# Feed-forward stage of a two-layer kernel: GpSimd's subtractions wait for VectorE's results

## The chip, the cores and the metric

The kernel runs on one core of one Trainium2 chip. The metric is the device time of one execution in microseconds (us), as the median of several runs. The engines are named PE (TensorE, matrix products), DVE (VectorE), ACT (ScalarE), POOL (GpSimd) and SP (SyncE, which here issues the DMAs). They run side by side, each through its own list of instructions in order, and wait for each other through semaphores, which are counters that one engine raises and another waits on.

## What is computed

Two transformer layers run over 1024 tokens of width 512. Each layer normalises its input, and adds an attention branch and a feed-forward branch to it. The stage that matters here is the feed-forward branch of the second layer, whose weights are made on the chip from two tensors each:

```python
def _binary_diff_weight(w, base):
    d = w - base
    coeff = jnp.mean(jnp.abs(d))
    return base + coeff * jnp.sign(d)
W1, W3, W2 = ...                       # each from (w, mean_w), 1792 x 512
gate = jnp.einsum('bsh,ih->bsi', hidden_states, W1)
up = jnp.einsum('bsh,ih->bsi', hidden_states, W3)
h = jax.nn.silu(gate) * up
return jnp.einsum('bsi,hi->bsh', h, W2)
```

The coefficients are ready long before this stage. The tokens are two batches of 512.

## The kernel before

The program is one block with a hand-written instruction list for each engine. Its stages follow one another: a first norm with a small feed-forward branch, a linear attention over 32 heads, a second norm, a softmax attention over 32 heads, and at the end (`binary_swiglu`, the last 9% of the time) the feed-forward stage of this change. Every product of float32 matrices is made as three matmuls of a high part and a low part (`mm3`, lines 87 to 89): so each operand X is stored as X_hi (a rounded copy, made by ACT) and X_lo = X - X_hi (made by DVE or POOL).

The 1792 inner columns are 14 blocks of 128, worked through in 7 pairs t = 0 to 6. Pair 0 is interleaved with the end of the attention, pairs 1 to 5 (on PE 1 to 6) are hardware loops. A pair has two blocks p = 0, 1. The names below are those of the functions, with (t, p) behind them:

- POOL `subtract_base(t, p)` (line 1481) makes d = w - base of a block's gate and up weights in place, 128x1024. It waits for the load alone. `difference2(t)` (line 1554) does the same for the pair's output weights. `low2(t)` (line 1558) makes the low part of the finished output weights, and waits for ACT's high part.
- ACT `sign(t, p)` takes the sign of d. DVE `weights(t, p)` (line 1638) makes wf = sign x coeff + base in two instructions of 128x512. ACT `high(t, p)` makes wf_hi, DVE `low(t, p)` (line 1649) makes wf_lo. `sign2`, `output_weights` and `high2` do the same for the output weights.
- PE `up(t, u)` for u = 0 to 3 (block u // 2, batch u % 2) makes gate and up for one block and one batch, 24 matmuls. PE `output(t, b)` adds the finished products of the pair before, 24 matmuls, behind `up(t, 0)` and `up(t, 1)`. So a pair is 144 matmuls.
- ACT `gate` takes silu of the gate half. DVE `product(t, u)` (line 1661) multiplies it by the up half into hid, reading one operand from PSUM. ACT `product_high` makes gf_hi, DVE `product_low` (line 1666) makes gf_lo. DVE `add_out(t, b)` (line 1645) adds four PSUM banks to the residual.

What sets the order around the change: DVE's list in a pair is weights(t, 1), product and product_low(t, 0), low(t, 1), add_out(t, 0), output_weights(t), product and product_low(t, 1), add_out(t, 1), **weights(t+1, 0), product(t, 2), product_low(t, 2), low(t+1, 0)**, product and product_low(t, 3). PE's `up(t+1, 0)`, the first work of the next pair, waits for low(t+1, 0) by the semaphore `wf_lo_done` (`w_lo_done` in the code). PE's output(t, 1) waits for the last add_out(t, 0).

The three semaphores that the change uses existed already. `wf_done` counts DVE's wf instructions, four per pair, so 4t + 2 means that weights(t, 0) is finished. `w_lo_done` counts low, so 2t + 1 means that low(t, 0) is finished. `hid_done` counts products, so 4t + 1 means that product(t, 0) is finished.

SP loads a block's w and base when weights of the pair before has read that buffer.

Of the kernel before, what the change touches and what calls it, by code (L numbers as in the profile page):

```python
# [1478 lines left out]
def subtract_base(nc, m, pool, t, p):  # L1479
    pool.wait_ge(m.f_loaded[p], 32 * t + 32)  # L1480
    nc.gpsimd.tensor_tensor(m.f_raw[p], m.f_raw[p], m.f_base[p], ALU.subtract).then_inc(m.f_d_done, 1)


def binary_swiglu(nc, m, sem, soft, fw_in, fm_in, out):
# [24 lines left out]
    wf_done = sem("wf_done")  # L1509
    w_hi_done = sem("wf_hi_done")  # L1510
    w_lo_done = sem("wf_lo_done")
# [7 lines left out]
    hid_done = sem("hid_done")  # L1519
# [6 lines left out]
    FP = IT // 2  # L1526
# [24 lines left out]
    def gpsimd(pool):  # L1551
        def difference2(t):
            pool.wait_ge(o_loaded, 64 * t + 64)
            nc.gpsimd.tensor_tensor(raw2, raw2, base2, ALU.subtract).then_inc(d2_done, 1)

        def low2(t):
            pool.wait_ge(o_hi_done, t + 1)
            nc.gpsimd.tensor_tensor(o_lo[:], wf2[:], o_hi[:].bitcast(f32), ALU.subtract).then_inc(o_lo_done, 1)

        difference2(0)  # L1560
        subtract_base(nc, m, pool, 1, 0)
        pool.wait_ge(soft.out_done, 8 * PAIRS)
        low2(0)
        with pool.Fori(1, FP - 1) as t:
            subtract_base(nc, m, pool, t, 1)
            difference2(t)
            subtract_base(nc, m, pool, t + 1, 0)
            low2(t)
        subtract_base(nc, m, pool, FP - 1, 1)
        difference2(FP - 1)  # L1570
        low2(FP - 1)

    def scalar(act):
        def sign(tp, p):
# [123 lines left out]
    def tensor(pe):  # L1698
# [39 lines left out]
        return h  # L1738

    return sync, gpsimd, scalar, vector, tensor, bank  # L1740


# [450 lines left out]
```

## Time and profile before

| | us |
|---|---|
| median of 3 runs | 2695.68 (2695.21 to 2695.75) |
| the profiled execution | 2693.86 |
| its span, first to last instruction | 2692.0 |
| PE busy | 2664.1 (99%) |
| DVE busy | 1751.5 (65%) |
| ACT busy | 1754.0 (65%) |
| POOL busy | 651.3 (24%) |
| feed-forward loop, from one pair to the next | 33.9 |

The profile is one execution. Each instruction has a start and a duration, and where its engine sat idle before it, the event that ended the idle time. Matmuls are pipelined: their durations overlap, so PE's rate is read from the distance of the starts. A duration on DVE or POOL includes time in which the instruction was issued but held. The median is 1.8 us above the profiled execution.

### The profile page before, as it was taken

The page shows a single profiled execution, that of the slowest core. Times are in us where ns is not written, and L with a number is a line of the kernel's source. Part 1 is how long each engine was busy: PE and PEld are TensorE (multiplying, and loading weights), DVE is VectorE, ACT ScalarE, POOL GpSimd, SP SyncE. Part 2 cuts the span into 40 slices and gives each one's busy share as a digit, 9 for nine tenths or more (in the row PEclk, how much of TensorE's full clock was granted, in tenths as well). Part 3 has the DMA queues.
Part 4 walks back from the last instruction along what each step waited for, and adds up shares of the span by engine and source line. Part 5 has one row for each costly group of instructions (what it writes and reads, how often), then busy time and mean ns, then how long its engine had stood idle before and what let it go on. Part 6 is the DMA issues. An engine that isn't in the chain of part 4 may idle for free.

```text
span 2692.0 us, 41324 instructions
## 1 busy us (share of the span) xinstructions
PE 2664.1 (99%) x14090; PEld 2289.9 (85%) x14090; DVE 1751.5 (65%) x2672; ACT 1754.0 (65%) x2621; POOL 651.3 (24%) x399
## 2 busy tenths in 40 slices
PE   9999999999999999999999999999999999999999
PEld 6888888888888888888888888888888888888777
DVE  4555555555555555578777777777777777776665
ACT  2766666666666666658778787777777877775332
POOL 5233233322333333323011111101111111012331
PEclk9999999999999999999999999999999999999999
DMA  4111111111111111010000000000000000012221
GB/s 171 60 49 52 48 55 44 59 59 59 59 59 59 56 52 59 29 38 32 32 31 31 31 31 31 12 19 31 31 31 31 31 31 0 31 39 94 94 93 47
DMA packets 40069, 128.46 MB, mean 48 GB/s; under 512 B 5280, under 2 KB 5408, under 8 KB 39648
## 3 DMA queue, kind: packets, MB, share of 16 engines
q1 hardware_dynamic: 40032, 128.00, 13.9%
q8 instruction: 20, 0.33, 0.0%
q14 instruction: 17, 0.14, 0.0%
HBM read 125.88 MB, written 2.10 MB: 48 GB/s over the span
## 4 chain that ended last, share of the span: by engine, by line
PE 93%; DVE 5%; issue 1%; ACT 1%; DVEq 0%; DMA 0%; SPq 0%; ACTq 0%
PE pS L89 10%; PE pS L88 10%; PE pS L87 10%; PE pQK L87 9%; PE pQK L89 9%; PE pQK L88 9%; PE pG L87 5%; PE pG L88 5%; PE pG L89 5%; PE pV L87 4%; PE pS L1389 4%; PE pV L88 4%; PE pV L89 4%; PE pQK L1425 1%; DVE sq_lo L1281 1%
## 5 line engine op out<-in xcount | busy, mean ns | idle before, releaser
L87 PE MATMUL pQK<-xT_hi,w_hi 128*128 128x512 f32 x1024 | 406.9, 397 | 0.3 <-DVE xT_lo L151 0.3
L89 PE MATMUL pQK<-xT_hi,w_lo 128*128 128x512 f32 x1024 | 399.5, 390 | 0.0
L88 PE MATMUL pQK<-xT_lo,w_hi 128*128 128x512 f32 x1024 | 399.1, 390 | 0.0
L87 PE MATMUL pV<-wv_hi,xT_hi 128*128 128x256 f32 x1024 | 292.4, 286 | 0.0
L88 PE MATMUL pV<-wv_lo,xT_hi 128*128 128x256 f32 x1024 | 289.6, 283 | 0.0
L89 PE MATMUL pV<-wv_hi,xT_lo 128*128 128x256 f32 x1024 | 289.6, 283 | 0.0
L597 POOL TENSOR_TENSOR sq_acc<-sq_acc,sq 128x512 f32<-128x512 f32 x64 | 83.0, 1297 | 777.4 <-ACT sq L657 777.4
L1116 POOL TENSOR_TENSOR w_lo<-raw,w_hi 128x512 fp32r<-128x512 f32 x64 | 81.7, 1296 | 719.0 <-ACT w_hi L1146 719.0
L735 DVE TENSOR_TENSOR pr<-pS,decay 128x512 f32<-128x512 f32 (+1 forms) x128 | 74.0, 620 | 236.0 <-PE pS L89 226.9
L89 PEld LDWEIGHTS pQK<-xT_hi,w_lo 128*128 128x128 f32 x1024 | 192.5, 188 | 41.1
L88 PEld LDWEIGHTS pQK<-xT_lo,w_hi 128*128 128x128 f32 x1024 | 192.9, 188 | 37.1
L87 PEld LDWEIGHTS pQK<-xT_hi,w_hi 128*128 128x128 f32 x1024 | 192.8, 188 | 37.1 <-DVE xT_lo L151 0.4
L88 PEld LDWEIGHTS pV<-wv_lo,xT_hi 128*128 128x128 f32 x1024 | 196.3, 192 | 2.5
L87 PEld LDWEIGHTS pV<-wv_hi,xT_hi 128*128 128x128 f32 x1024 | 196.1, 191 | 2.5
L89 PEld LDWEIGHTS pV<-wv_hi,xT_lo 128*128 128x128 f32 x1024 | 196.1, 191 | 0.0
L1173 ACT ACTIVATE sq<-qk 128x512 f32<-128x512 f32 x128 | 79.9, 635 | 178.0 <-DVE qk L1276 178.0
L1287 DVE SCALAR_TENSOR_TENSOR qkn<-qk,gqk,rst 128x512 f32<-128x512 f32 x128 | 90.5, 749 | 157.6 <-ACT rst L1183 157.6
L1167 ACT ACTIVATE pt_hi<-pS 128x512 fp32r<-128x512 f32 x256 | 131.5, 599 | 90.2 <-PE pS L1389 90.2
L89 PE MATMUL pS<-qk_hi,qk_lo 128*128 128x512 f32 (+3 forms) x512 | 182.1, 356 | 0.0
L88 PE MATMUL pS<-qk_lo,qk_hi 128*128 128x512 f32 (+3 forms) x512 | 181.9, 355 | 0.0
L87 PE MATMUL pS<-qk_hi 128*128 128x512 f32 (+3 forms) x512 | 178.7, 349 | 0.5 <-DVE qk_lo L1299 0.4
L87 PE MATMUL pS<-o_hi,g_hi 128*128 128x512 f32 x448 | 176.2, 393 | 0.0
(236 smaller groups left out, 7211.3 us busy)
## 6 DMA issues: line engine op xcount, KB each, us to landing
raw<-in_w SPq DMA_DIRECT2D x32, 768.0 KB, 4.3
raw_v<-in_v SPq DMA_DIRECT2D x32, 512.0 KB, 5.9
raw_o<-in_o SPq DMA_DIRECT2D x32, 512.0 KB, 3.4
raw<-in_w SPq DMA_DIRECT2D x32, 512.0 KB, 6.0
sw<-in_sum_w SPq DMA_DIRECT2D x32, 336.0 KB, 2.9
sm<-in_sum_m SPq DMA_DIRECT2D x32, 336.0 KB, 3.4
acc<-in_fw SPq DMA_DIRECT2D x7, 512.0 KB, 3.7
acc<-in_fm SPq DMA_DIRECT2D x7, 512.0 KB, 4.5
```

The source lines that it names most:

```text
L87: nc.tensor.matmul(dst, a_hi, b_hi, start=first, stop=False)
L88: nc.tensor.matmul(dst, a_hi, b_lo, start=False, stop=False)
L89: return nc.tensor.matmul(dst, a_lo, b_hi, start=False, stop=last)
L597: nc.gpsimd.tensor_tensor(sq_acc[:, b, :], sq_acc[:, b, :], sq[:], ALU.add).then_inc(sq_added, 1)
L735: ins = nc.vector.tensor_tensor(pr[:, a:z], bank, decay[:, pp, 0:z - a], ALU.mult)
L1116: ins = nc.gpsimd.tensor_tensor(w_lo[p][:, k], raw[p][:, k].rearrange("p (c n) -> p c n", c=DC), w_hi[p][:, k].bitcast(f32), ALU.subtract)
L1167: nc.scalar.activation(pt_hi[:, j, :], pS[:, j, :], ACT.Copy).then_inc(pt_hi_done, 1)
L1173: nc.scalar.activation(sq[:, k, :], qk[:, k, :], ACT.Square).then_inc(sq_done, 1)
L1281: nc.vector.tensor_tensor(sq_lo[:], sq[:], sq_hi[:].bitcast(f32), ALU.subtract).then_inc(sq_lo_done, 1)
L1287: nc.vector.scalar_tensor_tensor(qkn[:, k, :], qk[:, k, :], gqk[:, k:k + 1], rst[:, k, :], ALU.mult, ALU.mult).then_inc(qkn_done, 1)
L1389: ins = nc.tensor.transpose(pS[:, j, i * P:(i + 1) * P], probs[:, i, j * P:(j + 1) * P], ident[:])
L1425: nc.tensor.matmul(pQK[:, k, :], ones_r[:], sq_hi[:, k, :], start=True, stop=False)
```

## The change

POOL's list gets three waits per pair. `subtract_base(t, 1)` now waits until DVE has finished weights(t, 0), `difference2(t)` until DVE has finished low(t, 0), and `subtract_base(t+1, 0)` until DVE has finished product(t, 0). The sequence of the subtractions and of `low2` stays, and no other engine's list changes. The last pair is written with the same function.

```diff
         subtract_base(nc, m, pool, 1, 0)
         pool.wait_ge(soft.out_done, 8 * PAIRS)
         low2(0)
+        def pair(t, last=False):
+            pool.wait_ge(wf_done, 4 * t + 2)
+            subtract_base(nc, m, pool, t, 1)
+            pool.wait_ge(w_lo_done, 2 * t + 1)
+            difference2(t)
+            if not last:
+                pool.wait_ge(hid_done, 4 * t + 1)
+                subtract_base(nc, m, pool, t + 1, 0)
+            low2(t)
+
         with pool.Fori(1, FP - 1) as t:
-            subtract_base(nc, m, pool, t, 1)
-            difference2(t)
-            subtract_base(nc, m, pool, t + 1, 0)
-            low2(t)
-        subtract_base(nc, m, pool, FP - 1, 1)
-        difference2(FP - 1)
-        low2(FP - 1)
+            pair(t)
+        pair(FP - 1, last=True)
```

POOL's list before, in the loop over t = 1 to 5 (`f_raw` and `acc` hold the weights of the odd and the even block, `acc` also those of the output weights; `f_loaded_odd`, `f_loaded_even` and `of_loaded` are the loads; ISA is here a small register instruction):

```order
L1564 ISA
L1481 TENSOR_TENSOR f_raw_58<-f_raw_58,f_base_59 128x1024 [waits f_loaded_odd]
L1553 ISA
L1554 TENSOR_TENSOR acc<-acc 128x1024 [waits of_loaded]
L1480 ISA
L1481 TENSOR_TENSOR acc<-acc 128x1024 [waits f_loaded_even]
L1558 TENSOR_TENSOR of_lo<-wf_167,of_hi 128x1024 [waits of_hi_done]
L1564 REGISTER_ALU
L1564 COMPARE_AND_BRANCH
```

Behind low2 of one pair the list goes round to the next pair's first two subtractions with nothing but loads to wait for. POOL's list in the same loop now:

```order
L1574 ISA
L1480 ISA [waits wf_done]
L1481 TENSOR_TENSOR f_raw_58<-f_raw_58,f_base_59 128x1024 [waits f_loaded_odd]
L1567 ISA
L1553 ISA [waits wf_lo_done]
L1554 TENSOR_TENSOR acc<-acc 128x1024 [waits of_loaded]
L1570 REGISTER_ALU
L1480 ISA [waits hid_done]
L1481 TENSOR_TENSOR acc<-acc 128x1024 [waits f_loaded_even]
L1558 TENSOR_TENSOR of_lo<-wf_167,of_hi 128x1024 [waits of_hi_done]
L1574 REGISTER_ALU
L1574 COMPARE_AND_BRANCH
```

The four tensor instructions stand as before, and each of the three subtractions has a DVE semaphore ahead of it. The last pair, behind the loop, on POOL, as a difference of its rows:

```order
-L1481 TENSOR_TENSOR f_raw_58<-f_raw_58,f_base_59 128x1024 [waits f_loaded_odd]
-L1554 TENSOR_TENSOR acc<-acc 128x1024 [waits of_loaded]
+L1481 TENSOR_TENSOR f_raw_58<-f_raw_58,f_base_59 128x1024 [waits f_loaded_odd,wf_done]
+L1554 TENSOR_TENSOR acc<-acc 128x1024 [waits of_loaded,wf_lo_done]
 L1558 TENSOR_TENSOR of_lo<-wf_167,of_hi 128x1024 [waits of_hi_done]
```

There too two subtractions got a second wait, and nothing changed place.

## Rows read from the trace of the kernel before

**Rows 1.** The page, first part: busy time, share of the span, instructions.
```profile
PE 2664.1 (99%) x14090; PEld 2289.9 (85%) x14090; DVE 1751.5 (65%) x2672; ACT 1754.0 (65%) x2621; POOL 651.3 (24%) x399
```

**Rows 2.** Waits, 2500 to 2660 us: waiter, releaser, total us, times, longest.
```profile
PEld pQK L87 <- issue: 5.8, 5, 1.2
PE pQK L87 <- DVE wf_lo L1649: 3.7, 5, 0.7
```

**Rows 3.** Timeline of PE, end of pair 2: start, duration, instruction, idle before.
```profile
2530.30 0.39 PE L87 MATMUL pQK<-xT_hi,wf_hi 128*128 128x512 f32 x1
...
2540.96 0.39 PE L89 MATMUL pG<-xT_hi,wf_lo 128*128 128x512 f32 x1
2542.09 0.49 PE L87 MATMUL pQK<-xT_hi,wf_hi 128*128 128x512 f32 x1 [0.74 <-DVE wf_lo L1649]
2542.42 0.39 PE L88 MATMUL pQK<-xT_lo,wf_hi 128*128 128x512 f32 x1
```

**Rows 4.** Timeline of PE, from up(3, 1) into output(3, 1).
```profile
2558.32 0.39 PE L89 MATMUL pG<-xT_hi,wf_lo 128*128 128x512 f32 x1
...
2558.94 0.40 PE L88 MATMUL pS<-of_lo,gf_hi 128*128 128x512 f32 x1
```

**Rows 5.** Windows: stretch, length, busy PE, PEld, DVE, ACT, POOL, clock, DMA.
```profile
2508.20:2542.09 33.89, 33.15 (x145) 26.87 (x145) 21.51 (x24) 10.63 (x14) 10.46 (x4) 1.00 0.28 93
...
2609.85:2643.75 33.90, 33.17 (x145) 26.88 (x145) 21.39 (x24) 10.63 (x14) 10.44 (x4) 1.00 0.19 63
```

**Rows 6.** The chain that ended last, just ahead of PE's start at 2542.09.
```profile
2541.97 0.12 issue
```

**Rows 7.** Timeline of POOL, from low2(2) on.
```profile
2532.22 2.41 POOL L1558 TENSOR_TENSOR of_lo<-wf,of_hi 128x1024 fp32r<-128x1024 f32 x1 [20.59 <-ACT of_hi L1621]
2534.60 2.84 POOL L1481 TENSOR_TENSOR f_raw<-f_raw,f_base 128x1024 f32<-128x1024 f32 x1
2537.40 2.87 POOL L1554 TENSOR_TENSOR acc<-acc 128x1024 f32<-128x1024 f32 x1
2543.18 2.40 POOL L1481 TENSOR_TENSOR acc<-acc 128x1024 f32<-128x1024 f32 x1 [2.91 <-DMA acc<-in_fm]
```

**Rows 8.** Timeline of DVE, from weights(3, 0) to product_low(3, 0).
```profile
2534.23 0.95 DVE L1638 SCALAR_TENSOR_TENSOR wf<-sq_acc,coeff,acc 128x512 f32<-128x512 f32 x1
2535.11 2.88 DVE L1638 SCALAR_TENSOR_TENSOR wf<-sq_acc,coeff,acc 128x512 f32<-128x512 f32 x1
2537.91 0.68 DVE L1661 TENSOR_TENSOR hid<-pQK,silu 128x512 f32<-128x512 f32 x1
2539.29 1.53 DVE L1666 TENSOR_TENSOR gf_lo<-hid,gf_hi 128x512 fp32r<-128x512 f32 x1 [0.70 <-ACT gf_hi L1593]
2540.74 1.21 DVE L1649 TENSOR_TENSOR wf_lo<-wf,wf_hi 128x1024 fp32r<-128x1024 f32 x1
...
2543.41 2.72 DVE L1666 TENSOR_TENSOR gf_lo<-hid,gf_hi 128x512 fp32r<-128x512 f32 x1 [0.70 <-ACT gf_hi L1593]
2546.05 1.40 DVE L1638 SCALAR_TENSOR_TENSOR wf<-sq_acc,coeff,f_base 128x512 f32<-128x512 f32 x2
2548.50 0.69 DVE L1661 TENSOR_TENSOR hid<-pQK,silu 128x512 f32<-128x512 f32 x1 [1.05 <-ACT silu L1588]
2553.97 0.69 DVE L1666 TENSOR_TENSOR gf_lo<-hid,gf_hi 128x512 fp32r<-128x512 f32 x1 [4.78 <-ACT gf_hi L1593]
```

**Rows 9.** Timeline of ACT, the same stretch.
```profile
2535.94 0.60 ACT L1588 ACTIVATE silu<-pQK 128x512 f32<-128x512 f32 x1 [2.85 <-PE pQK L89]
2538.62 0.63 ACT L1593 ACTIVATE gf_hi<-hid 128x512 fp32r<-128x512 f32 x1 [2.08 <-DVE hid L1661]
2539.16 1.04 ACT L1582 ACTIVATE wf_hi<-wf 128x1024 fp32r<-128x1024 f32 x1
```

**Rows 10.** Timeline of PE in the softmax loop, last matmul of an iteration, first of the next.
```profile
1343.46 0.39 PE L89 MATMUL pG<-pt_hi,v_lo 128*128 128x512 f32 x1
1343.69 1.91 PE L1389 MATMUL pS<-ident,acc 128*128 128x128 f32 x16
```

## The prediction

> **What bounds the kernel now.** I read the page's busy times first: PE is busy for 99% of the span [rows 1], so a change on POOL, busy for 24%, can matter only where PE waits for something that POOL delays. Next the waits of the feed-forward loop: PE's matmuls wait there for DVE's wf_lo, five times, 3.7 us in all, and at the same five places the weight loads ahead of them stand idle, 5.8 us in all with no releaser named [rows 2]. The timeline of PE gives the place and the true size. In up(2, 2) and up(2, 3) the matmuls start at an even distance: 47 distances from 2530.30 to 2540.96, so 10.66 / 47 = 0.227 us each [rows 3]. Then up(3, 0) starts at 2542.09, and the matmul behind it at 2542.42. Two distances took 1.46 us in place of 0.45, a loss of 1.01 us. A second, smaller loss stands ahead of output(3, 1): 2558.32 to 2558.94 is 0.62 in place of 0.45, so 0.17 us [rows 4]. The windows show the same sum from outside: a pair takes 33.89 us [rows 5], its 144 matmuls would take 144 x 0.227 = 32.7, and the 1.2 us between are these two losses. With the slightly wider distances just behind each restart I take 1.03 us for the first and 0.2 for the second.
>
> Why is wf_lo late? DVE's timeline [rows 8] against POOL's [rows 7]. The second wf instruction of weights(3, 0) starts at 2535.11 and takes 2.88 us, though a wf instruction elsewhere takes 0.70 (two in 1.40 at 2546.05). POOL's subtract_base(3, 1), issued at 2534.60, runs until 2537.44, and wf ends at 2537.99, 0.55 behind it. Then gf_lo, 0.69 us at 2553.97, takes 1.53 at 2539.29: POOL's difference2(3) ends at 2540.27, gf_lo at 2540.82, again 0.55 behind. A third time gf_lo at 2543.41 takes 2.72 and ends at 2546.13, 0.55 behind subtract_base(4, 0). POOL pays too: 2.84 and 2.87 us in place of 2.40. So here a subtraction on POOL and a DVE instruction with two operands in SBUF don't run at once: one is held until the other is done. The product into hid, with one operand in PSUM, took its usual 0.68 at 2537.91 in the middle of difference2, so it isn't held. The chain that makes PE late is therefore wf (held 2.2 us), hid, gf_hi, gf_lo (held 0.84), wf_lo, and PE 0.12 to 0.14 us behind it [rows 6].
>
> **The change, part by part.** It adds three waits per pair to POOL's list, and register instructions too short to matter beside a subtraction; it removes no work. I put the new order onto the clock of the trace, at the end of pair 2.
>
> First wait, subtract_base(3, 1) behind weights(3, 0). low2(2) still runs from 2532.22 to 2534.63 and still holds the first wf instruction until 2535.18. The second now finds POOL waiting and takes 0.70: it ends at 2535.81 in place of 2537.99. The subtraction starts some 0.1 us later (POOL's start behind a releaser isn't shown for a register wait; the nearest row, PE behind wf_lo, has 0.12) and runs from 2535.9 to 2538.3. hid is now set by ACT's silu, done at 2535.94 + 0.60 = 2536.54 [rows 9], so it runs to 2537.24. gf_hi follows (0.03 + 0.63) to 2537.90; wf_hi starts 0.54 behind gf_hi's start, as at 2539.16 against 2538.62, and ends at 2538.85. gf_lo is held by the subtraction until 2538.3 and ends 0.55 later, 2538.85. wf_lo then takes its 1.21 and ends at about 2540.1, in place of 2541.95.
>
> PE would want its next matmul at 2540.96 + 0.227 = 2541.19, and wf_lo 0.14 ahead of that, 2541.05. So wf_lo is early by 0.95 us, and the loss of 1.03 goes entirely. What is late next at this place is PE's own rate.
>
> Second wait, difference2(3) behind wf_lo: 2540.2 to 2542.6. gf_lo(2, 3) starts at 2543.41, so nothing is held. ACT needs the result for sign2(3), more than 10 us later. Cost nothing; the cover is those 10 us.
>
> Third wait, subtract_base(4, 0) behind product(3, 0). hid(3, 0) starts at 2548.50 [rows 8], 1.03 earlier now, and ends at 2548.2; the subtraction runs to 2550.7. DVE's next instruction with two SBUF operands is gf_lo(3, 0), at 2553.97 - 1.03 = 2552.9. Nothing is held, with 2.2 us to spare. What is queued behind on POOL is low2(3), which waits for of_hi, an event like the one that released low2(2) at 2532.22 after 20.59 us of idle time [rows 7]; it's 33.9 us later and isn't touched. The load for this subtraction had landed by 2543.18, some 5 us ahead of the new start. SP's loads hang on weights, which only comes earlier.
>
> The second loss of PE stays. It is set by a chain that begins with the end of output(3, 0) on PE (gf_hi, gf_lo at 2553.97, wf_lo, four add_out), with no POOL instruction beside it before or after.
>
> The count: low(t+1, 0) on PE's path with subtractions beside it is that of t+1 = 2 to 6, five times, as the waits say [rows 2]. In pair 0's tail PE doesn't wait for wf_lo, so nothing is won there. At the end POOL has only low2(6) left, as before. **Sum: 5 x 1.03 = 5.15 us.** Bounds: 5 x 1.01 = 5.05 without the wider distances, and 5 x (1.03 + 0.2) = 6.15 if the second loss went too. From below: the loss comes back as far as wf_lo is more than 0.95 us later than worked out.
>
> The span becomes 2692.0 - 5.15 = 2686.85, the profiled execution 2693.86 - 5.15 = 2688.7. The median of the runs stands 1.82 us above the profiled execution, so I subtract from it: 2695.68 - 5.15 = **2690.5 us**, 0.19% less.
>
> **The rivals.** (a) The gap is no wait for DVE. All five lie where PE's loop goes round to its next pair, and the loads' idle time has no releaser [rows 2]. If the jump costs PE that 1 us, moving POOL's work wins nothing: 2695.7. Against it: PE starts 0.14 us behind wf_lo's end, and in the softmax loop the last matmul of one iteration and the first of the next stand 0.23 us apart [rows 10], PE's usual distance. The Trainium skill ("Runtime: NRT & Kernel Launch", Instruction fetch mechanics) says that a taken branch whose target isn't in the window of instructions held causes a fetch stall; by that rule the gap could be the jump's and the time 2695.7. The softmax loop's rows show no such stall, so by that rule, as far as the trace bears it out, I give little to it.
>
> (b) The gain is partial. POOL starts subtract_base(t, 1) late, and holds gf_lo longer. Up to 0.95 us of delay is free; from there each us is lost again in each pair, so 1.5 us late gives 5 x (1.03 - 0.55) = 2.4 us, 2693.3, and 2 us late gives nothing. Against it: POOL had its registers ready while it waited, and nothing is queued ahead.
>
> (c) Slower. The third wait puts subtract_base(t+1, 0) into the gap ahead of gf_lo(t, 0), which begins the chain of the second loss. That chain has no slack, it is late already. If the subtraction starts more than 2.2 us behind hid, it holds gf_lo, and each us goes to PE. At worst a whole 2.4 us: 5 x 2.4 = 12.0 lost against 5.15 won, 2702.5. It decides from a hold of 1.03 us, a start 3.3 us behind hid. Against it: the load is there 5 us early and POOL has nothing else to do.
>
> That the waits don't bind is excluded by the rows: at the end of low2(2), 2534.63, wf is not done. Only for t = 1 is the first wait met at once.
>
> **How the numbers follow.** The loss goes in full: 0.82. (a) 0.06, (b) 0.07, (c) 0.05. About 0.2%, 5.4 us, is what a measurement of this kernel can tell from no change, and the forecast lies just inside that, at 5.15. The three runs lie within 0.5 us of each other, and my term within 0.25 below and 1.0 above, so I give a good third of the 0.82 to over 0.2%: faster 0.31. The rest, 0.51, with (a), (b) is within: 0.64. Slower 0.05. The range takes the full case with its bounds: low 2695.68 - 6.15 = 2689.5; high 2692.5, which takes in 0.4 us lost again in each pair, 5 x (1.03 - 0.4) = 3.2 won. Outside are (a), (c) and half of (b).
>
> **What would show it.** In the changed kernel: from one pair to the next 32.9 us in place of 33.89; no wait of PE for wf_lo; both wf instructions of weights(t+1, 0) under 1 us; a gf_lo of about 1 us behind them, held by subtract_base(t+1, 1); difference2 and subtract_base(t+1, 0) at 2.40 us each; the 0.2 us ahead of output(t, 1) unchanged. The prediction is wrong if PE's gap at the start of a pair stays though wf_lo ends early, or if gf_lo(t, 0) is held.

## The result, and the profile after

| | before | changed |
|---|---|---|
| median of 16 runs, us | 2693.22 (2692.30 to 2695.75) | 2688.54 (2686.55 to 2690.41) |
| profiled execution, us | 2693.86 | 2688.22 |
| its span, us | 2692.0 | 2686.4 |
| from one pair to the next, us | 33.89 | 32.82 |

The ratio of the runs is 0.9981, with a 95% interval of 0.9974 to 0.9988: 0.19% faster, as was forecast, and just inside the 0.2% that the prediction took as the bound of what can be told from no change. The interval, 0.12% to 0.26%, reaches to both sides of that bound, so that the result fell on the likelier side is in part luck. The time itself, 2688.54 us, lies 1 us under the range that was given (2689.5 to 2692.5): the gain was right, the level that it was subtracted from was not.

POOL and DVE at the end of pair 2 in the changed kernel, from their timelines (start, duration, instruction, idle time before it and what ended it); this part of the trace lies 1.40 us earlier than in [rows 7] and [rows 8]:

```profile
2530.82 2.41 POOL L1558 TENSOR_TENSOR of_lo<-wf,of_hi 128x1024 fp32r<-128x1024 f32 x1 [14.32 <-ACT of_hi L1626]
2534.61 2.40 POOL L1481 TENSOR_TENSOR f_raw<-f_raw,f_base 128x1024 f32<-128x1024 f32 x1 [1.38 <-DVE wf L1643]
2538.90 2.40 POOL L1554 TENSOR_TENSOR acc<-acc 128x1024 f32<-128x1024 f32 x1 [1.89 <-DVE wf_lo L1654]
2546.92 2.40 POOL L1481 TENSOR_TENSOR acc<-acc 128x1024 f32<-128x1024 f32 x1 [5.62 <-DVE hid L1666]
```

```profile
2532.82 1.62 DVE L1643 SCALAR_TENSOR_TENSOR wf<-sq_acc,coeff,acc 128x512 f32<-128x512 f32 x2
2535.17 0.69 DVE L1666 TENSOR_TENSOR hid<-pQK,silu 128x512 f32<-128x512 f32 x1 [0.73 <-ACT silu L1593]
2536.56 0.99 DVE L1671 TENSOR_TENSOR gf_lo<-hid,gf_hi 128x512 fp32r<-128x512 f32 x1 [0.70 <-ACT gf_hi L1598]
2537.51 1.22 DVE L1654 TENSOR_TENSOR wf_lo<-wf,wf_hi 128x1024 fp32r<-128x1024 f32 x1
...
2542.00 0.69 DVE L1671 TENSOR_TENSOR gf_lo<-hid,gf_hi 128x512 fp32r<-128x512 f32 x1 [0.70 <-ACT gf_hi L1598]
2543.04 1.42 DVE L1643 SCALAR_TENSOR_TENSOR wf<-sq_acc,coeff,f_base 128x512 f32<-128x512 f32 x2 [0.34 <-ACT sq_acc L1582]
...
2551.52 0.69 DVE L1671 TENSOR_TENSOR gf_lo<-hid,gf_hi 128x512 fp32r<-128x512 f32 x1 [4.78 <-ACT gf_hi L1598]
```

The three subtractions now start 0.17 to 0.18 us behind the ends of the wf pair, of wf_lo and of hid, and each takes 2.40 us, where [rows 7] has 2.84 and 2.87. On DVE the wf pair takes 1.62 us (it was 0.95 and 2.88 in [rows 8]), the first gf_lo 0.99 (1.53), the second 0.69 (2.72). wf_lo ends at 2538.73.

PE at the head of pair 3 and ahead of output(3, 1), from its timeline; compare [rows 3] and [rows 4]:

```profile
2539.55 0.39 PE L89 MATMUL pG<-xT_hi,wf_lo 128*128 128x512 f32 x1
2539.78 0.39 PE L87 MATMUL pQK<-xT_hi,wf_hi 128*128 128x512 f32 x1
2540.01 0.39 PE L88 MATMUL pQK<-xT_lo,wf_hi 128*128 128x512 f32 x1
...
2555.87 0.39 PE L89 MATMUL pG<-xT_hi,wf_lo 128*128 128x512 f32 x1
2556.14 0.50 PE L87 MATMUL pS<-of_hi,gf_hi 128*128 128x512 f32 x1
2556.48 0.40 PE L88 MATMUL pS<-of_lo,gf_hi 128*128 128x512 f32 x1
```

At the head of the pair the starts are 0.23 us apart, PE's usual distance: the loss is gone. Ahead of output(3, 1) 0.61 us pass where 0.45 would do: the second loss stays. The waits of the loop (waiter, releaser, us in all, times, longest), as in [rows 2], have neither of the two rows of PE's weight loads and matmuls at the head of a pair any more. POOL now waits there instead:

```profile
POOL acc L1481 <- DVE hid L1666: 22.5, 4, 5.6
...
POOL acc L1554 <- DVE wf_lo L1654: 9.4, 5, 1.9
...
POOL f_raw L1481 <- DVE wf L1643: 6.8, 5, 1.4
```

The windows of a pair, as in [rows 5] (stretch, length, busy PE, PEld, DVE, ACT, POOL, granted clock, DMA):

```profile
2506.96:2539.78 32.82, 32.82 (x145) 26.95 (x144) 17.08 (x23) 10.62 (x14) 9.61 (x5) 1.00 0.28 96
2539.78:2572.59 32.81, 32.81 (x145) 26.96 (x144) 17.08 (x23) 10.62 (x14) 9.61 (x5) 1.00 0.29 96
```

So a pair is 1.07 us shorter, and DVE is busy for 17.08 us in place of 21.51 with the same instructions: 4.4 us of it had been time held. Of these, about 1.05 counted. Five heads give 5 x 1.07 = 5.35 us of the 5.6 between the two spans. Most of the rest lies ahead of the change: the first matmul behind the last softmax transposes starts at 2446.82 us in the trace of the changed kernel and at 2447.01 in the one before.

### The profile page after: what moved, and what is told of

The parts are those of the page before. It is cut to its first block, busy times and chain, and to the rows that moved or that the text cites. A ratio compares the mean times of both kernels' runs of the same rounds, so it can differ in the third digit from the quotient of the medians.

```text
span 2686.4 us, 41341 instructions
## 1 busy us (share of the span) xinstructions
PE 2662.5 (99%) x14090; PEld 2290.6 (85%) x14090; DVE 1728.4 (64%) x2672; ACT 1754.1 (65%) x2621; POOL 647.0 (24%) x399
## 4 chain that ended last, share of the span: by engine, by line
PE 95%; DVE 3%; issue 1%; ACT 0%; DVEq 0%; DMA 0%; SPq 0%; ACTq 0%
PE pS L89 10%; PE pS L88 10%; PE pS L87 10%; PE pQK L87 10%; PE pQK L89 10%; PE pQK L88 10%; PE pG L87 5%; PE pG L88 5%; PE pG L89 5%; PE pV L87 5%; PE pV L88 4%; PE pV L89 4%; PE pS L1389 4%; PE pQK L1425 1%; DVE sq_lo L1281 1%; PE pQK L1426 1%
```

## Experiments

Two theories. Mine: POOL's subtraction and a DVE instruction with two SBUF operands exclude each other, and a hold costs time only where it lies on the chain to wf_lo (or on the chain ahead of output(t, 1)). Rival: the holds count by their length, wherever they are. The first four kernels have some of the three waits, the next two move a wait, then come the second loss and a kernel with hardly any work on POOL. The edits are shown against the changed kernel unless something else is said. The window of a pair is shown for each, and the ratio is to the kernel before, which was run again beside each group of experiments.

**The first wait alone.**

```diff
             pool.wait_ge(wf_done, 4 * t + 2)
             subtract_base(nc, m, pool, t, 1)
-            pool.wait_ge(w_lo_done, 2 * t + 1)
             difference2(t)
             if not last:
-                pool.wait_ge(hid_done, 4 * t + 1)
                 subtract_base(nc, m, pool, t + 1, 0)
```

> Only the first of the three waits (subtract_base(t, 1) behind weights(t, 0)). My theory, holds on the way to wf_lo: the subtraction now holds gf_lo for some 0.4 us, difference2 gets in behind gf_lo, and holds wf_lo for its whole 2.4 us, so wf_lo ends some 0.35 us later than before the change. PE's loss at the head of a pair grows from 1.03 to about 1.4 us, a pair takes 34.2 us, the kernel is about 1.8 us slower than before the change, although it has one of the waits. Rival, each hold that is taken away counts by its length: the 2.2 us of wf are gone, so PE's loss is gone and the kernel is as fast as the changed one, 5.2 us under before.

Measured: 2695.36 us, ratio 1.0009 (1.0000 to 1.0018), 2.0 us more than before. POOL, DVE and the window of a pair, of this kernel:

```profile
2537.78 2.40 POOL L1481 TENSOR_TENSOR f_raw<-f_raw,f_base 128x1024 f32<-128x1024 f32 x1 [1.38 <-DVE wf L1641]
2540.14 2.84 POOL L1554 TENSOR_TENSOR acc<-acc 128x1024 f32<-128x1024 f32 x1
```

```profile
2539.74 1.00 DVE L1669 TENSOR_TENSOR gf_lo<-hid,gf_hi 128x512 fp32r<-128x512 f32 x1 [0.70 <-ACT gf_hi L1596]
2540.68 3.39 DVE L1652 TENSOR_TENSOR wf_lo<-wf,wf_hi 128x1024 fp32r<-128x1024 f32 x1
```

```profile
2509.96:2544.20 34.24, 33.15 (x144) 26.88 (x145) 19.89 (x24) 10.63 (x14) 10.98 (x5) 1.00 0.27 92
```

The hold of wf is gone, and still the pair is longer: difference2 slips in behind gf_lo and holds wf_lo, 3.39 us in place of 1.22. The pair is 0.35 us longer than before (34.24 against 33.89), so the loss at its head has grown to about 1.4 us. The rival, by lengths, is out: it had the whole 5.2 us won. With this one wait alone a pair is longer than with none; for the whole kernel the interval of the ratio just touches no difference.

**The second wait alone.**

```diff
-            pool.wait_ge(wf_done, 4 * t + 2)
             subtract_base(nc, m, pool, t, 1)
             pool.wait_ge(w_lo_done, 2 * t + 1)
             difference2(t)
             if not last:
-                pool.wait_ge(hid_done, 4 * t + 1)
                 subtract_base(nc, m, pool, t + 1, 0)
```

> Only the second wait (difference2(t) behind low(t, 0)). My theory: wf stays held by subtract_base(t, 1) and ends at the same place, gf_lo isn't held any more (0.69 us), wf_lo ends some 0.5 us earlier than before the change. PE's loss at the head of a pair is about 0.5 in place of 1.03 us, a pair takes 33.4 us, the kernel gains about 2.6 us on before. Rival, by lengths of holds: 0.84 us of 1.03 won in each pair, 4.2 us in all.

Measured: 2690.80 us, ratio 0.9992 (0.9983 to 1.0001), 2.5 us less than before. DVE and the window, of this kernel:

```profile
2533.08 3.76 DVE L1641 SCALAR_TENSOR_TENSOR wf<-sq_acc,coeff,acc 128x512 f32<-128x512 f32 x2
...
2538.15 0.69 DVE L1669 TENSOR_TENSOR gf_lo<-hid,gf_hi 128x512 fp32r<-128x512 f32 x1 [0.70 <-ACT gf_hi L1596]
2539.10 1.23 DVE L1652 TENSOR_TENSOR wf_lo<-wf,wf_hi 128x1024 fp32r<-128x1024 f32 x1 [0.26 <-ACT wf_hi L1585]
```

```profile
2507.04:2540.46 33.42, 33.17 (x145) 26.88 (x145) 21.39 (x23) 10.62 (x15) 10.42 (x4) 1.00 0.28 96
```

wf is held as before (3.76 us for two), gf_lo is free, and somewhat more than half of the loss is left: 33.42 lies between 33.89 and 32.82. The rival had 0.84 us of each pair won; it was 0.47.

**The third wait alone.**

```diff
-            pool.wait_ge(wf_done, 4 * t + 2)
             subtract_base(nc, m, pool, t, 1)
-            pool.wait_ge(w_lo_done, 2 * t + 1)
             difference2(t)
             if not last:
                 pool.wait_ge(hid_done, 4 * t + 1)
```

> Only the third wait (subtract_base(t+1, 0) behind product(t, 0)). My theory: gf_lo(t, 3) takes 0.69 in place of 2.72 us and weights(t+1, 1) comes 1.7 us earlier, but PE waits for neither: its loss of 1.03 us at the head of a pair stays, a pair takes 33.9 us, the kernel is within 0.4 us of before. Rival, by lengths of holds: the longest hold of the pair but one, 2.0 us, is gone, so a gain of up to 5 us.

Measured: 2693.93 us, ratio 1.0003 (0.9993 to 1.0012), 0.6 us more than before and no difference that the interval shows. DVE, and the window, of this kernel:

```profile
2543.77 0.69 DVE L1669 TENSOR_TENSOR gf_lo<-hid,gf_hi 128x512 fp32r<-128x512 f32 x1 [0.70 <-ACT gf_hi L1596]
```

```profile
2508.58:2542.45 33.87, 33.13 (x145) 26.87 (x145) 19.63 (x24) 10.63 (x14) 10.44 (x4) 1.00 0.27 94
```

A hold of 2 us is gone (DVE is busy for 19.63 in place of 21.51 us) and the pair is as long as before.

**The first two waits, without the third.**

```diff
             if not last:
-                pool.wait_ge(hid_done, 4 * t + 1)
                 subtract_base(nc, m, pool, t + 1, 0)
```

> The first two waits, without the third. My theory: the third does nothing for PE, so a pair takes 32.8 us as in the changed kernel, and the time is within 0.5 us of the changed kernel's; gf_lo(t, 3) is held again (over 1.5 us). Rival, all three needed: part of the 5.2 us comes back.

Measured: 2687.76 us, ratio 0.9981 (0.9972 to 0.9990), the same ratio as the changed kernel's. Its median is 0.8 us lower, where 0.5 had been expected at most; the runs of each kernel scatter by more than that. DVE, and the window, of this kernel:

```profile
2540.71 2.21 DVE L1670 TENSOR_TENSOR gf_lo<-hid,gf_hi 128x512 fp32r<-128x512 f32 x1 [0.70 <-ACT gf_hi L1597]
```

```profile
2505.66:2538.49 32.83, 32.83 (x146) 26.95 (x144) 18.52 (x23) 10.62 (x14) 9.57 (x5) 1.00 0.28 96
```

gf_lo(t, 3) is held for 1.5 us again, and a pair takes 32.83 us. The third wait doesn't shorten a pair. What the change wins comes from its first two waits, and needs both.

**The third wait, later.** This prices a hold on the chain ahead of output(t, 1), the prediction's rival that ends slower.

```diff
-                pool.wait_ge(hid_done, 4 * t + 1)
+                pool.wait_ge(g_hi_done, 4 * t + 1)
                 subtract_base(nc, m, pool, t + 1, 0)
```

> The changed kernel, with the third wait later: subtract_base(t+1, 0) waits for ACT's high part of product(t, 0) (gf_hi) in place of product(t, 0) itself, some 4.7 us later, when DVE begins the chain ahead of output(t, 1). It prices the rival of the prediction that ends slower. My theory: the subtraction holds wf_lo (or gf_lo) of that chain for about 2 us, and since the chain has no slack PE loses all of it: 0.2 becomes about 2.2 us ahead of output(t, 1), five times, so about 10 us slower than the changed kernel and 5 slower than before the change. Rival, the chain has slack or the hold is short: same time as the changed kernel.

Measured: 2698.28 us, ratio 1.0019 (1.0009 to 1.0028), 4.8 us more than before and 9.7 more than the changed kernel. POOL, DVE and the window, of this kernel:

```profile
2557.76 2.81 POOL L1481 TENSOR_TENSOR acc<-acc 128x1024 f32<-128x1024 f32 x1 [10.37 <-ACT gf_hi L1598]
```

```profile
2557.61 0.69 DVE L1671 TENSOR_TENSOR gf_lo<-hid,gf_hi 128x512 fp32r<-128x512 f32 x1 [4.78 <-ACT gf_hi L1598]
2558.56 3.09 DVE L1654 TENSOR_TENSOR wf_lo<-wf,wf_hi 128x1024 fp32r<-128x1024 f32 x1 [0.26 <-ACT wf_hi L1587]
```

```profile
2511.18:2545.86 34.68, 32.93 (x145) 26.95 (x144) 18.95 (x23) 10.62 (x14) 10.01 (x5) 1.00 0.26 91
```

DVE was 0.15 us ahead with gf_lo, so POOL was held first (2.81 us) and then held wf_lo, 3.09 in place of 1.22. The 1.87 us went straight to PE: a pair takes 34.68 us, 1.86 more than in the changed kernel.

**The first wait, later.** How narrow is the place?

```diff
-            pool.wait_ge(wf_done, 4 * t + 2)
+            pool.wait_ge(hid_done, 4 * t - 1)
             subtract_base(nc, m, pool, t, 1)
```

> The changed kernel, with the first wait later: subtract_base(t, 1) waits for product(t-1, 2) in place of weights(t, 0), some 1.4 us later (2535.9 in place of 2534.5 on the clock of the changed kernel's trace). It tries how narrow the place is: the prediction said that 0.95 us of delay is free. My theory: the subtraction runs from 2536.0 to 2538.4, gf_lo is held until then and ends at 2538.95, wf_lo ends at 2540.2 in place of 2538.7, and PE, which wants it 0.14 us ahead of 2539.78, loses about 0.6 us in each of five pairs: a pair takes 33.4 us, the kernel is about 3 us slower than the changed one and still 2 under before. Rival, any start behind weights will do: no difference to the changed kernel.

Measured: 2691.60 us, ratio 0.9993 (0.9983 to 1.0003), 2.1 us less than before and 3.1 more than the changed kernel. POOL, DVE and the window, of this kernel:

```profile
2535.98 2.40 POOL L1481 TENSOR_TENSOR f_raw<-f_raw,f_base 128x1024 f32<-128x1024 f32 x1 [2.80 <-DVE hid L1666]
```

```profile
2536.52 2.42 DVE L1671 TENSOR_TENSOR gf_lo<-hid,gf_hi 128x512 fp32r<-128x512 f32 x1 [0.70 <-ACT gf_hi L1598]
```

```profile
2506.00:2539.40 33.40, 33.09 (x146) 26.86 (x145) 18.91 (x24) 10.62 (x14) 9.61 (x4) 1.00 0.28 94
```

gf_lo is held until 2538.4, and PE loses 0.58 us at the head of a pair (33.40 against 32.82). A start 1.4 us later spends the whole margin and gives back more than half of the gain.

**The second loss, in the changed kernel and in the one before.** PE's output(t, 1) waits for each bank as it comes to it, the same edit in both kernels:

```diff
-            if b == 1:
-                pe.wait_ge(out_added, 8 * (t - 1) + 4)
             pe.wait_ge(g_lo_done, 4 * t - 1 if b == 0 else 4 * t)
             pe.wait_ge(o_lo_done, t)
             for j in range(ST):
+                if b == 1:
+                    pe.wait_ge(out_added, 8 * (t - 1) + j + 1)
                 ts = slice(j * P, (j + 1) * P)
```

In the changed kernel:

> The changed kernel, with PE's output(t, 1) waiting for each bank's add_out(t, 0) as it comes to the bank, in place of waiting for all four ahead of the first. My theory: the second loss (0.17 to 0.28 us, six pairs) and the last one (1.07 us between the two last outputs) go, 1.1 + 1.1 = 2.2 us less than the changed kernel; it would beat both kernels. Rival: PE then waits for the later banks, and nothing is won.

In the kernel before:

> The kernel before the change, with PE's output(t, 1) waiting bank by bank. My theory: the two losses of a pair add up and don't hide each other, so it gains 2.2 us on before (the small losses and the last one) and keeps the loss of 1.03 us at the head of a pair. Rival: what is won ahead of output(t, 1) is lost again at the head of the next pair, since DVE's chain to wf_lo is no earlier: then about 1.1 us, that of the last outputs alone.

Measured in the changed kernel: 2685.99 us, ratio 0.9971 (0.9960 to 0.9981), 2.6 us under the changed kernel's median, where 2.2 were expected. PE ahead of output(3, 1), and the window, of this kernel:

```profile
2555.18 0.39 PE L89 MATMUL pG<-xT_hi,wf_lo 128*128 128x512 f32 x1
2555.41 0.39 PE L87 MATMUL pS<-of_hi,gf_hi 128*128 128x512 f32 x1
```

```profile
2506.45:2539.08 32.63, 32.63 (x145) 27.04 (x144) 17.09 (x23) 10.62 (x14) 9.60 (x5) 1.00 0.28 96
```

Now 144 matmuls take 32.63 us, 0.227 each: PE has no loss left in a pair. In the changed kernel PE's waits of 2500 us and later had one row, ahead of the last output:

```profile
PE pS L87 <- DVE xres L1650: 0.8, 1, 0.8
```

In this kernel they have none. Its median is under those of both kernels; its ratio's interval and the changed kernel's overlap, and it's the window and the missing wait that show the gain.

Measured in the kernel before: 2691.59 us, ratio 0.9992 (0.9983 to 1.0001), 1.9 us less. Its window:

```profile
2508.36:2542.02 33.66, 32.93 (x144) 26.94 (x145) 21.36 (x24) 10.62 (x14) 10.45 (x4) 1.00 0.27 93
```

The pair is 0.23 us shorter than before, and the loss at its head stays: 33.66 is 1.03 us above the 32.63 of the kernel without a loss. So what is won ahead of output(t, 1) isn't lost again at the head, the two losses add up, and the rival is out. The ratio alone, whose interval reaches 1, wouldn't decide it.

**Hardly any work on POOL.** This is the kernel before, with no wait added, and the subtractions of the loop and of the last pair leave out all but 16 of their 1024 columns, so it computes with other weights. The edit against the kernel before, without the lines of the last pair:

```diff
+        def small_base(t, p):
+            pool.wait_ge(m.f_loaded[p], 32 * t + 32)
+            nc.gpsimd.tensor_tensor(m.f_raw[p][:, :, 0:8], m.f_raw[p][:, :, 0:8], m.f_base[p][:, :, 0:8], ALU.subtract).then_inc(m.f_d_done, 1)
+
+        def small2(t):
+            pool.wait_ge(o_loaded, 64 * t + 64)
+            nc.gpsimd.tensor_tensor(raw2[:, :, 0:8], raw2[:, :, 0:8], base2[:, :, 0:8], ALU.subtract).then_inc(d2_done, 1)
+
         with pool.Fori(1, FP - 1) as t:
-            subtract_base(nc, m, pool, t, 1)
-            difference2(t)
-            subtract_base(nc, m, pool, t + 1, 0)
+            small_base(t, 1)
+            small2(t)
+            small_base(t + 1, 0)
             low2(t)
...
```

> The kernel before the change, without its waits, but with the subtractions of the loop cut to 16 of their 1024 columns (the rest of the weight differences isn't made, so the signs are those of w). POOL then holds DVE for almost nothing. My theory: PE's loss at the head of a pair goes as it does with the change, a pair takes 32.8 us, and the time is within 0.5 us of the changed kernel's: the waits win all that there was to win from POOL. Rival: the loss at the head of a pair stays (then it wasn't the holds), or a pair is under 32.6 us (then POOL still costs PE in the changed kernel).

Measured: 2688.80 us, ratio 0.9981 (0.9972 to 0.9990), within 0.3 us of the changed kernel's median. The window:

```profile
2507.16:2540.00 32.84, 32.84 (x145) 26.95 (x144) 16.82 (x23) 10.62 (x14) 3.92 (x4) 1.00 0.28 96
```

POOL is busy for 3.9 us of a pair in place of 10.46, with no wait added, and the pair takes 32.84 us. So the loss at the head was POOL's holds, and the waits win all that there was to win from them.

## Why the prediction was right, and where it was wrong

**Wrong: the level.** The failed step is the term 2695.68 of the sum: "The median of the runs stands 1.82 us above the profiled execution, so I subtract from it", with "the three runs lie within 0.5 us of each other" as its measure of scatter. Three runs had shown 2695.21 to 2695.75. Sixteen, these three among them, show 2692.30 to 2695.75, with the median at 2693.22, and the medians beside the experiments are 2693.34, 2693.46 and 2693.66. The three stood at the upper end of a spread of 3.5 us, which is most of the gain that was forecast. From 2693.22 the same sum gives 2688.07; measured are 2688.54. The range was built from what was unknown about the change, and had no term for what was unknown about the base. The profiled execution, 2693.86, should have been a warning: it is 1.35 us under the lowest of the three. The prediction's other sum, from that execution, gave 2688.7 us, and the profiled execution of the changed kernel took 2688.22.

**Right: the gain and its size.** 5.15 us, 0.19%, were worked out; the ratio says 0.19%, the medians 4.7, the profiled executions 5.6. The loss at the head of a pair went in full: PE's wait for wf_lo is gone at all five heads, and a pair takes 32.82 us in place of 33.89 (32.9 was forecast).

**Right: the mechanism.** wf, gf_lo and wf_lo came out where the sum had put them. On the clock of [rows 3] gf_lo ends at 2538.95 (2538.85 was forecast) and wf_lo at 2540.1 (2540.1). POOL starts 0.17 us behind wf's end, where the prediction had taken 0.1 from a row of PE. The margin to PE is 2539.78 - 0.14 - 2538.73 = 0.91 us (0.95). The kernel with hardly any work on POOL shows that the holds are the cause, and the first wait alone that it is their place that counts. The Trainium skill ("SBUF — State Buffer", Who interferes with whom) says that a VectorE instruction with two SBUF inputs and a GpSimd instruction that reads SBUF share a port, that the later one blocks fully, and that the order of issue decides which; the rows shown here agree, most plainly where DVE's gf_lo was 0.15 us ahead and POOL's subtraction, 2.81 us in place of 2.40, was held first.

**Right: the third wait wins nothing.** The windows of the kernels with it alone (33.87 against 33.89 us) and without it (32.83 against 32.82) show that, and show no cost either. Both medians are higher with it, by 0.6 and 0.8 us, which is inside the scatter of the runs.

**Rival (a), the loop's jump, is out.** PE goes round its loop as before, and the gap there is 0.23 us. The stall that the Trainium skill ("Runtime: NRT & Kernel Launch", Instruction fetch mechanics) gives for a taken branch out of the instructions held doesn't show in this loop either; no run shows whether the target was held.

**Rival (b), a late start, and rival (c), a hold ahead of output(t, 1), didn't happen,** but both prices are real. A start 1.4 us late costs 0.58 us a pair. The prediction's rule gives 0.45, what lies beyond the margin; the rest may be PE's wider distance behind a restart (0.33 us in [rows 3]), which no run shows apart. A subtraction on the second chain costs 1.86 us a pair, where 2.4 was the upper end. That subtraction starts 4.9 us behind hid and holds wf_lo; a start 2.2 to 3.3 us behind hid, which would hold gf_lo as the rival has it, was not tried.

**The second loss stayed** at 0.16 to 0.17 us ahead of output(3, 1), as forecast, and comes off with PE's wait split by bank, which shortens a pair by 0.19 us.

## What to carry to other kernels

A helper engine that works ahead as early as it can isn't free if it excludes another engine while it runs: look for the instruction whose duration is several times its usual one, see what ran beside it, and follow its successors to the engine that waits. Then move the helper's work by a wait into a gap of the chain, and check each piece, because moving the first alone can push the second onto a worse place. For an effect of 0.2%, take the base from many runs, or state the forecast as a difference.

## What the runs showed of the hardware

**A hold passes from one to the other.** In the kernel with the first wait alone two subtractions are queued on POOL. The held gf_lo gets in between them and ends at 2540.74 us, 0.56 behind the end of the first subtraction, and the second then takes 2.84 us in place of 2.40. So here back-to-back work on POOL doesn't hold one DVE instruction for the sum of both; it holds two of them in turn.

**Part of the scatter lies ahead of this stage.** Between the two attentions PE is busy for only part of the time (17.03 of the 20 us from 1180 on in the trace before), and its granted clock falls to the lower of its two levels, 1.2 in place of 2.4 GHz, for a while. The same window in three kernels' traces, all with the same program up to there (stretch, length, busy PE, PEld, DVE, ACT, POOL, granted clock, DMA):

Kernel with the first two waits:

```profile
1227.00:1240.00 13.00, 10.29 (x46) 8.74 (x47) 9.81 (x16) 9.11 (x13) 7.45 (x6) 0.87 0.01 5
```

Kernel before:

```profile
1227.00:1240.00 13.00, 10.56 (x42) 8.90 (x43) 9.27 (x13) 8.82 (x12) 7.46 (x6) 0.74 0.00 1
```

Kernel with the first wait alone, which has a second stretch earlier:

```profile
1180.00:1200.00 20.00, 17.31 (x90) 14.72 (x90) 19.01 (x41) 13.18 (x22) 2.45 (x2) 0.91 0.08 27
1227.00:1240.00 13.00, 8.65 (x34) 7.28 (x34) 9.92 (x15) 10.17 (x17) 7.45 (x6) 0.74 0.11 45
```

A mean of 0.74 over 13 us is 6.8 us at half clock, 0.87 is 3.4, and the third trace has some 10 in all. In these three the feed-forward stage is reached in step with it: the first matmul behind the last softmax transposes starts at 2445.47, 2447.01 and 2448.53 us. All eleven traces together are less even. It starts at 2445.47 and 2446.37 us in the two with 3.4 us at the lower level, between 2446.02 and 2447.45 in the seven with 6.8, and at 2448.53 and 2449.18 in the two with some 10. So a longer stretch at the lower level goes with a later arrival, by up to about 3 us, but traces with the same stretch differ by 1.4 us too. That the clock alone makes the scatter of the runs isn't shown; it is a part that the traces show.
